# Two intermediate arrays laid out in longer runs in device memory, and one mask pass over both halves of the taps

## The chip, the cores and the metric

The kernel runs on one core of one Trainium2 chip. The metric is the device time of one execution in microseconds (us), as a median over runs. The chip's other cores do nothing here.

## The reference, cut to what matters

Eight images `x` of 256 channels by 128 by 128 pixels in fp32 go through two layers. The first layer is a convolution block, and its result is added to `x`:

```
h      = pw1_w @ x + pw1_b                          # 256 -> 256 channels, per pixel
mask   = top 128 of 256 channels by sigmoid(fc2(relu(fc1(mean(h)))))
h      = relu(h);  offsets = tanh(off_w @ mean(h) + off_b)
sel    = (h * mask)[:, :128]
outs   = [depthwise conv of sel with 3x3, 5x5 and 7x7 taps, scaled and shifted by the offsets]
y      = pw_w @ concat(outs) + pw_b + x             # 384 -> 256 channels, per pixel
```

The second layer projects `y` to 16 maps, takes their 2-D Fourier transform, raises or lowers frequencies by a histogram of their directions, transforms back, multiplies by a 256x16 matrix and adds `y`.

## The kernel before, in words

All five engines run hand-written programs that meet at counting semaphores; there is no scheduler, so the order of work is the order of the code. SP issues nearly all DMAs, in one queue and in program order. A loop over the eight images goes through these stages.

**Stage A.** `x` comes in 32 pieces of four image rows (`NCH`, 512 pixels of 256 channels, 512 KB each). TensorE makes `h`, ScalarE and VectorE split it into an fp16 high and an fp16 low half, and both stay on chip in `arena`. The histogram and the gains of the image before are worked out on the side.

**Stage B.** The small dense layers give the mask, the offsets and the taps.

**Stage C, the convolution.** One channel's image lies as 128 tiles (8 by 16 pixels each). For each of the 128 channels TensorE multiplies it by a table of shifted taps, in nine matmuls (line 1331). The tables are made four channels at a time: ScalarE copies the high halves of the taps out of PSUM (`high_taps`, line 625), VectorE subtracts for the low halves (`low_taps`, line 926), and then `place` multiplies the taps by 0/1 masks into the table, once for the high half and once for the low one: one operation over `mask1` (line 930) and two over `mask2` (line 935) each time. ScalarE copies a channel's three results (3 by 128 values in each of 128 partitions, `gst`, line 633), and SP stores them to the array `conv_out` in device memory, one DMA of 192 KB per channel (line 392). From the second image on, stage C also finishes the image before: SP loads `y` from the array `block_out` (line 347), TensorE makes the second layer's last product (line 1314), VectorE adds (`mix_add`, line 954), SP stores the output (line 354). A mix group of 512 pixels goes with every four channels. When 112 channels are stored, SP starts a read of their first tile row (line 417).

**Stage D, the block's result.** In 32 chunks of four image rows SP loads `x` again (line 290) and, for every two chunks, one row of tiles of all 128 channels from `conv_out` (`load_g`, line 442: channels are the partitions, 8 runs of 1536 bytes in each, 1536 KB). Two buffers `gl` take these reads in turn, and a read waits for `glo_done`, that is until GpSimd has done with the buffer. ScalarE converts a chunk to fp16 (line 654), GpSimd subtracts for the low half (line 543), TensorE multiplies (line 1386), VectorE adds bias and `x` (line 986) and SP stores `y` to `block_out` (line 448).

**Stage E** makes the first half of the transform. After the last image a final stage does the second layer's last product for image 8 alone.

In device memory the two arrays are laid out so that a stored run is this long:

```
g_dram = nc.dram_tensor("conv_out", [P, NTX, NTY, 2, OUT3 // 2], F32, kind="Internal").ap()   # 1536 bytes per tile
y_dram = nc.dram_tensor("block_out", [KH, P, PIX], F32, kind="Internal").ap()                 # 2048 bytes per piece
```

Of the kernel before, what the change touches and what calls it, by code (L numbers as in the profile page):

```python
# [13 lines left out]
P = 128  # L14
# [7 lines left out]
GST = 8  # L22
# [34 lines left out]
HB = 2 * NOH  # L57
WORK5 = 2 * 16 * NBINS
PW_SCALE = 64.0
# [12 lines left out]
def build(nc, t):  # L72
    with ExitStack() as ctx:
# [77 lines left out]
        wtap = work5[:, 0:TAPS]  # L151
        vlo = work5[:, TAPS:TAPS + VCH * VEL].rearrange("p (c f) -> p c f", c=VCH)
        assert TAPS + VCH * VEL <= pwm_at
        vhi = [work3[:, 2 * G + i * VCH * VEL:2 * G + (i + 1) * VCH * VEL].rearrange("p (c f) -> p c f", c=VCH) for i in range(2)]
        assert 2 * G + 2 * VCH * VEL <= t3
# [9 lines left out]
        xr2 = [sb(f"xr{i}", [P, KH, 2 * CHUNK]) for i in range(XSLOTS // 2)]  # L165
        xr = [xr2[s // 2][:, :, (s % 2) * CHUNK:(s % 2 + 1) * CHUNK] for s in range(XSLOTS)]
# [3 lines left out]
        gst += [yst2[:, i * OUT3:(i + 1) * OUT3] for i in range(4)]  # L170
        tap_sum = [spare[:, 0:TAPS0], yst2[:, 0:TAPS - TAPS0]]
        pwT = spare[:, TAPS0:TAPS0 + 3 * C].rearrange("p (q c) -> p q c", q=3)
# [57 lines left out]
        conv_ready, conv_out = sem("conv_ready"), sem("conv_out")  # L230
        g_out = [sem(f"g_out{s}") for s in range(GST)]
        g_in = [sem(f"g_in{s}") for s in range(2)]
# [52 lines left out]
        def _(sp):  # L285
            def load_x(n, phase, j, s):
                sp.wait_ge(x_used, n * XQ + j * 4 + (phase * NCH + (1 + s if phase else 2 * (s // 2) + 2)))
                sp.sem_inc(passed["sp"], 1)
                src = x_in_d[bass.ds(n, 1), :, :, bass.ds((j * 4 + s) * CHUNK, CHUNK)].rearrange("n h p x -> p (n h) x")
                sp.dma_start(xr[s], src).then_inc(x_in[s], 16)  # L290

# [49 lines left out]
            def load_y(n, j, s, free):  # L341
                if free:
                    sp.wait_ge(out_done[s], (n - 1) * OI + j * 16)
                else:
                    sp.wait_ge(x_used, n * XQ + j * 4 + (NCH + 1 + s))
                sp.sem_inc(passed["sp"], 1)
                sp.dma_start(xr[s], y_dram[:, :, bass.ds((j * 4 + s) * CHUNK, CHUNK)].rearrange("h p x -> p h x"))\
                    .then_inc(x_in[s], 16)
# [40 lines left out]
            def conv_group(n, j, g, slots):  # L389
                for s in slots:  # L390
                    sp.wait_ge(conv_out, n * P + j * 16 + (4 * g + s + 1 + CR))
                    sp.dma_start(g_dram[bass.ds(j * 16 + (4 * g + s), 1)].rearrange("c x y h f -> (c x y) (h f)"),  # L392
                                 gst[4 * (g % 2) + s])\
                        .then_inc(g_out[4 * (g % 2) + s], 16)

            def phase_c(n, mix):
# [14 lines left out]
                for g in range(4):  # L411
                    groups(J4 - 1, g, 1 if g else 2)
                    if g == 1:
                        for s in range(GST):
                            sp.wait_ge(g_out[s], n * GI + 16 * (EARLY // GST + 1))
                            sp.sem_inc(passed["sp"], 1)
                        sp.dma_start(gl[0][0:EARLY], g_dram[0:EARLY, :, 0, :, :])\
                            .then_inc(g_early, 16)
                if mix:
                    mix_group(n, J4 - 1, 3, False, False)  # L420

            def phase_d(n):
                for s in range(GST):
                    sp.wait_ge(g_out[s], n * GI + 16 * (P // GST + 1))
                    sp.sem_inc(passed["sp"], 1)
# [24 lines left out]

                sp.dma_start(gl[0][EARLY:P], g_dram[EARLY:P, :, 0, :, :]).then_inc(g_in[0], 16)
                for s in range(2):
# [98 lines left out]
        def _(act):  # L551
            S = nc.scalar
            for s in range(GST):
                act.sem_inc(g_out[s], 16)
# [72 lines left out]
            def conv_block(n, jj, i, more):  # L627
                for g in range(4):
                    for s in range(4):
                        act.wait_ge(conv_ready, n * P + jj * (2 * CB) + (i * CB + 4 * g + s + 1 + CY))  # L630
                        slot = 4 * (g % 2) + s
                        act.wait_ge(g_out[slot], n * GI + jj * 64 + (i * 32 + 16 * (g // 2 + 1)))
                        S.copy(gst[slot].rearrange("p (g e s) -> p g e s", e=2, g=GROUPS), conv_groups(ps[s][:, 0:OUT3]))\  # L633
# [15 lines left out]
            def phase_d(n):  # L649

                def convert(j, s):
                    act.wait_ge(g_in[s // 2], n * (16 * J4) + j * 16 + 16)
                    act.wait_ge(pw_ready, n * NCH + j * 4 + (s + 1))
                    S.copy(tiles(gh[s % 2]), gl[s // 2][:, :, s % 2, :]).then_inc(gh_done, 1)  # L654
# [12 lines left out]

                act.wait_ge(g_early, n * 16 + 16)
                act.sem_inc(passed["act"], 1)
# [68 lines left out]
        def _(dve):  # L738
# [189 lines left out]
            def place(i, h, v):  # L928

                V.tensor_tensor(toep[i][:, h, :, 0:T1].rearrange("p c (e f) -> p c e f", e=3),  # L930
                                v.unsqueeze(2).to_broadcast([P, VCH, 3, VEL]),
                                k["mask1"][:].unsqueeze(1).to_broadcast([P, VCH, 3, VEL]), ALU.mult)
                ins = None
                for u in range(2):
                    ins = V.tensor_tensor(  # L935
                        toep[i][:, h, :, T1 + u * 2 * UDE:T1 + (u + 1) * 2 * UDE].rearrange("p c (e f) -> p c e f", e=2),
                        v[:, :, u * DOWN:u * DOWN + UDE].unsqueeze(2).to_broadcast([P, VCH, 2, UDE]),
                        k["mask2"][:, u].unsqueeze(1).to_broadcast([P, VCH, 2, UDE]), ALU.mult)
# [693 lines left out]
```

## Time and profile before

| | |
|---|---|
| Median of three runs | 4520.72 us (4514.58 to 4525.01) |
| The profiled execution's own time | 4516.34 us |
| Its span in the trace | 4514.5 us |
| Busy share of the span: PE / DVE / ACT / POOL | 84% / 73% / 62% / 34% |
| DMA moved | 1186.40 MB in 736261 packets, 263 GB/s over the span |
| Largest DMA issues | 512 loads of `x`, 256 stores and 256 loads of `block_out`, 1024 stores and 136 reads of `conv_out` |

The page's busy shares are means over stages that have different limits, so they don't say what a change in one stage is worth. A share of the DMA engines near 1.0 in a stretch means that the 16 engines always had a packet in work there; it can stand above 1.0, because packets are counted from start to end and neighbours overlap a little.

### The profile page before, as it was taken

To read this page: it belongs to the slowest core of one execution; us is meant where nothing else is said; L and a number is where in the kernel's file an instruction comes from. 1 tells how busy PE (TensorE), PEld (TensorE's weight loads), DVE (VectorE), ACT (ScalarE), POOL (GpSimd) and SP (SyncE) were. 2 spreads that over 40 slices of the span, in tenths; PEclk is the share of its full clock that TensorE was granted. 3 is DMA by queue.
4 is the path that set the end of the run, shared out by engine and by line. 5 is a ranking of instruction groups with operands and counts; after the bars stand their busy time and mean duration, and the time that the engine had idled before them with its cause. 6 is when DMAs were issued, how large, how long until landed. Compare 5 with 4: busy or idle time off the path is not lost.

```text
span 4514.5 us, 105038 instructions
## 1 busy us (share of the span) xinstructions
PE 3797.3 (84%) x31008; PEld 2497.5 (55%) x31008; DVE 3282.4 (73%) x5949; ACT 2786.7 (62%) x4521; POOL 1535.9 (34%) x1416
## 2 busy tenths in 40 slices
PE   8789979899797997979979789798897888887962
PEld 5674557545575455744567445673466735566440
DVE  6786679666796767966779567895669955797653
ACT  6677657575575755756657566576656666665730
POOL 1337213371143702436024450335403262133710
PEclk9899999899899998989989999899998999999975
DMA  5369639995499955999459984699747997389939
GB/s 173 117 194 384 239 106 314 326 392 187 126 335 334 371 172 151 333 339 352 155 175 335 346 326 143 209 342 355 288 141 232 343 364 259 121 279 331 383 140 304
DMA packets 736261, 1186.40 MB, mean 263 GB/s; under 512 B 120574, under 2 KB 386223, under 8 KB 735952
## 3 DMA queue, kind: packets, MB, share of 16 engines
q1 hardware_dynamic: 686800, 1144.60, 73.4%
q0 software_dynamic: 49152, 37.87, 3.8%
q8 instruction: 171, 2.80, 0.3%
q14 instruction: 138, 1.13, 0.1%
HBM read 666.27 MB, written 478.15 MB: 253 GB/s over the span
## 4 chain that ended last, share of the span: by engine, by line
issue 27%; PE 26%; DVE 18%; POOL 14%; DMA 5%; SPq 5%; ACT 3%; DVEq 1%; POOLq 0%; ACTq 0%
POOL work L543 13%; PE ps L1331 5%; PE ps L1243 5%; DVE work L930 5%; PE ps L1227 3%; DVE work L935 2%; SPq L392 2%; DVE work L781 2%; DMA work<-conv_out 2%; PE ps L1232 2%; PE ps L1250 2%; PE ps L1386 1%; DVE xr L954 1%; ACT side L605 1%; DMA out<-xr 1%
## 5 line engine op out<-in xcount | busy, mean ns | idle before, releaser
L1331 PE MATMUL ps<-work,arena 128*128 128x384 f16 x3072 | 1047.1, 341 | 119.3 <-DVE work L935 57.3
L508 POOL DMA_DIRECT2D ends<-arena x384 | 209.5, 547 | 2016.5 <-DVE arena L790 1185.0
L1386 PE MATMUL ps<-work,pwh 128*128 128x512 f16 x3072 | 736.4, 384 | 185.1 <-issue 124.4
L1331 PE MATMUL ps<-work,side 128*128 128x224 f16 x3072 | 807.5, 263 | 2.1 <-ACT side L605 0.7
L1331 PE MATMUL ps<-work,ends 128*128 128x192 f16 x3072 | 765.7, 249 | 0.0
L986 DVE SCALAR_TENSOR_TENSOR yst<-ps,xr 128x512 f32<-128x512 f32 x512 | 329.9, 686 | 551.7 <-PE ps L1386 290.4
L930 DVE TENSOR_TENSOR work<-work,k_mask 128x2304 f16<-128x2304 f16 x512 | 691.7, 1351 | 5.1 <-PE ps L1331 1.4
L1386 PEld LDWEIGHTS ps<-work,pwh 128*128 128x128 f16 x3072 | 284.4, 98 | 609.8 <-issue 308.5
L543 POOL TENSOR_TENSOR work<-arena,work 128x1536 f16<-128x1536 f32 x128 | 425.7, 3327 | 551.9 <-ACT work L654 551.8
L1331 PEld LDWEIGHTS ps<-work,arena 128*128 (+1 forms) x3072 | 442.4, 144 | 255.4 <-issue 228.8
L543 POOL TENSOR_TENSOR work<-work 128x1536 f16<-128x1536 f32 x128 | 432.3, 3377 | 170.9 <-ACT work L654 170.9
L1331 PEld LDWEIGHTS ps<-work,ends 128*128 128x128 f16 x3072 | 441.9, 144 | 67.5 <-issue 10.0
L524 POOL DMA_DIRECT2D ends<-arena x768 | 453.8, 592 | 42.4 <-issue 7.4
L633 ACT COPY work<-ps 128x384 f32<-128x384 f32 x512 | 245.4, 483 | 353.6 <-PE ps L1331 317.2
L1331 PEld LDWEIGHTS ps<-work,side 128*128 128x128 f16 x3072 | 455.5, 148 | 10.4 <-issue 9.8
L605 ACT COPY side<-arena 64x1920 f16 (+1 forms) x256 | 458.2, 1796 | 4.6
L992 DVE TENSOR_TENSOR arena<-yst,arena 128x1024 f16<-128x1024 f32 x256 | 455.6, 1780 | 1.0 <-ACT arena L659 0.9
L781 DVE TENSOR_TENSOR work<-xr,work 128x512 f16<-128x512 f32 x512 | 329.5, 686 | 113.4 <-ACT work L572 112.1
L954 DVE TENSOR_TENSOR xr<-ps,xr 128x512 f32<-128x512 f32 x512 | 327.7, 681 | 94.0 <-PE ps L1314 93.8
L1243 PE MATMUL ps<-w1h,work 128*128 128x128 f16 x4096 | 394.7, 222 | 0.0
L1386 PE MATMUL ps<-work,pwl 128*128 128x512 f16 x1536 | 380.7, 384 | 0.0
L572 ACT ACTIVATE work<-xr 128x512 f16<-128x512 f32 x512 | 315.4, 620 | 79.0 <-DMA xr<-in_x 36.6
(202 smaller groups left out, 6682.5 us busy)
## 6 DMA issues: line engine op xcount, KB each, us to landing
xr<-in_x SPq DMA_DIRECT2D x512, 512.0 KB, 7.5
block_out<-yst SPq DMA_DIRECT2D x256, 512.0 KB, 6.8
xr<-block_out SPq DMA_DIRECT2D x256, 512.0 KB, 6.0
out<-xr SPq DMA_DIRECT2D x256, 512.0 KB, 5.0
conv_out<-work SPq DMA_DIRECT2D x512, 192.0 KB, 4.7
conv_out<-yst SPq DMA_DIRECT2D x512, 192.0 KB, 4.6
work<-conv_out SPq DMA_DIRECT2D x64, 1536.0 KB, 9.8
arena<-conv_out SPq DMA_DIRECT2D x56, 1536.0 KB, 9.6
```

The costliest lines, as they stand in the source:

```text
L524: pool.dma_start(corners[q0:q0 + n_p:TX, tx, to:to + RUN], block[p0:p0 + n_p:TX, sx, at:at + RUN])\
L543: PL.tensor_tensor(tiles(glo[s % 2]), gl[s // 2][:, :, s % 2, :], tiles(gh[s % 2]), ALU.subtract).then_inc(glo_done, 1)
L572: ins = S.activation(xh[s % 2][:, h, :].rearrange("p (t r x) -> p t r x", t=4, r=TY), xr_tiles(s)[:, h], ACT.Identity, accum_out=xs[:, h, ...
L605: S.copy(rows[p, x, to:to + RUN], block[p, x, at:at + RUN]).then_inc(side_done[i], 1)
L781: ins = V.tensor_tensor(low, xr_tiles(s)[:, h], high, ALU.subtract)
L930: V.tensor_tensor(toep[i][:, h, :, 0:T1].rearrange("p c (e f) -> p c e f", e=3), v.unsqueeze(2).to_broadcast([P, VCH, 3, VEL]), k["mask1"] ...
L954: ins = V.tensor_tensor(xr[g][:, h, :], ps[4 + h][:, :], xr[g][:, h, :], ALU.add)
L986: ins = V.scalar_tensor_tensor(out=yst[g][:, h, :], in0=ps[2 * g + h][:, :], scalar=1.0 / (PW1_SCALE * PW_SCALE), in1=xr[s][:, h, :], op0= ...
L992: V.tensor_tensor(y_hl[1][s % 2], yst[s % 2], y_hl[0][s % 2], ALU.subtract).then_inc(yl_done, 1)
L1243: mm = T.matmul(ps[2 + g][:, r * P:(r + 1) * P], part[g][:, h, r * P:(r + 1) * P], w[:, h, 0:P], start=False, stop=(r == ROWS - 1 and h == ...
L1331: return T.matmul(out, lhs, rhs, start=start, stop=stop, skip_group_check=True)
L1386: mm = T.matmul(ps[2 * g + h][:, :], w[:, q, h * P:(h + 1) * P], parts[d][:, 2 - q if g else q], start=(i == 0 and q == 0), stop=(i == 2 a ...
```

## The change

There are three edits.

1. `block_out` gets the shape [32, 128, 1024]: one partition's 2 by 512 values of a piece lie together, 4096 bytes. The SBUF side of these DMAs is made contiguous as well: in stages C and D a slot of `xr` is one half of its buffer (`xr_flat`), while stage A's loads keep the old interleaved view (`xa`).
2. `conv_out` gets the shape [64, 8, 16, 2, 2, 192]: two channels of a pair lie side by side in each tile, so that one store writes both, 3072 bytes per partition, 384 KB. It waits for the second channel's copy. A read that has the channels as partitions must now take even and odd channels apart: each `load_g` is two DMAs of 64 partitions, every second partition each; the early read of 112 channels is two of 56, and the read of the last 16 is two of 8.
3. `place` masks both halves in three operations in place of six. The high and low taps of four channels now lie side by side (`vhl`), in `work3` and in `work5` in turn; the buffer `work5` grows by 384 elements for it.

```diff
-        vlo = work5[:, TAPS:TAPS + VCH * VEL].rearrange("p (c f) -> p c f", c=VCH)
-        vhi = [work3[:, 2 * G + i * VCH * VEL:2 * G + (i + 1) * VCH * VEL].rearrange("p (c f) -> p c f", c=VCH) for i in range(2)]
+        both = [work3[:, 2 * G:2 * G + 2 * VCH * VEL], work5[:, TAPS:TAPS + 2 * VCH * VEL]]
+        vhl = [v.rearrange("p (k f) -> p k f", k=2 * VCH) for v in both]
+        vhi, vlo = ([v[:, h * VCH:(h + 1) * VCH, :] for v in vhl] for h in range(2))
...
-        g_dram = nc.dram_tensor("conv_out", [P, NTX, NTY, 2, OUT3 // 2], F32, kind="Internal").ap()
-        y_dram = nc.dram_tensor("block_out", [KH, P, PIX], F32, kind="Internal").ap()
+        g_dram = nc.dram_tensor("conv_out", [P // 2, NTX, NTY, 2, 2, OUT3 // 2], F32, kind="Internal").ap()
+        y_dram = nc.dram_tensor("block_out", [NCH, P, KH * CHUNK], F32, kind="Internal").ap()
...
             def conv_group(n, j, g, slots):
-                for s in slots:
-                    sp.wait_ge(conv_out, n * P + j * 16 + (4 * g + s + 1 + CR))
-                    sp.dma_start(g_dram[bass.ds(j * 16 + (4 * g + s), 1)].rearrange("c x y h f -> (c x y) (h f)"),
-                                 gst[4 * (g % 2) + s])\
-                        .then_inc(g_out[4 * (g % 2) + s], 16)
+                pair = slots[0] // 2
+                sp.wait_ge(conv_out, n * P + j * 16 + (4 * g + slots[1] + 1 + CR))
+                sp.dma_start(g_dram[bass.ds(j * 8 + (2 * g + pair), 1)].rearrange("c x y b h f -> (c x y) (b h f)"),
+                             gst_pair[2 * (g % 2) + pair]).then_inc(g_out[2 * (g % 2) + pair], 16)
...
-                    sp.dma_start(gl[i], g_dram[:, :, bass.ds(j * 2 + i, 1), :, :].rearrange("c x y h f -> c x (y h) f"))\
-                        .then_inc(g_in[i], 16)
+                    for b in range(2):
+                        sp.dma_start(gl[i][b:P:2], g_dram[:, :, bass.ds(j * 2 + i, 1), b, :, :].rearrange("c x y h f -> c x (y h) f"))\
+                            .then_inc(g_in[i], 16)
...
-                    sp.dma_start(y_dram[:, :, bass.ds((j * 4 + s) * CHUNK, CHUNK)].rearrange("h p x -> p h x"),
-                                 yst[s % 2]).then_inc(y_out[s % 2], 16)
+                    sp.dma_start(y_dram[bass.ds(j * 4 + s, 1)].rearrange("c p x -> (c p) x"),
+                                 yst2[:, s % 2 * KH * CHUNK:(s % 2 + 1) * KH * CHUNK]).then_inc(y_out[s % 2], 16)
...
-                V.tensor_tensor(vlo, v_at, vhi[i], ALU.subtract).then_inc(v_low, 1)
+                V.tensor_tensor(vlo[i], v_at, vhi[i], ALU.subtract).then_inc(v_low, 1)
...
-                place(i, 0, vhi[i])
-                place(i, 1, vlo).then_inc(t_ready, 1)
+                place(i).then_inc(t_ready, 1)
```

On VectorE one step of stage C, four channels with a mix group, stood like this before (`work` is the table and the taps, `k_mask` the masks, `psv` the taps in PSUM, `xr` the mix group):

```order
L930 TENSOR_TENSOR work<-work,k_mask 128x4x576
L935 TENSOR_TENSOR work<-work,k_mask 128x4x112 x2
L930 TENSOR_TENSOR work<-work,k_mask 128x4x576
L935 TENSOR_TENSOR work<-work,k_mask 128x4x112 x2
L924 ISA
L925 REGISTER_ALU
L926 TENSOR_TENSOR work<-psv,work 128x768
L950 REGISTER_ALU
L954 TENSOR_TENSOR xr<-ps,xr 128x512 x2
```

With the change the same step on VectorE is this:

```order
L937 TENSOR_TENSOR work<-work,k_mask 128x8x576
L942 TENSOR_TENSOR work<-work,k_mask 128x8x112 x2
L930 ISA
L931 REGISTER_ALU
L932 TENSOR_TENSOR work<-psv,work 128x768
L956 REGISTER_ALU
L960 TENSOR_TENSOR xr<-ps,xr 128x512 x2
```

Six masking operations have become three with twice the elements, and nothing else has moved in the step.

In SP's queue four chunks of stage D's loop held these DMAs before (`arena` and `work` are the two buffers `gl`):

```order
L448 DMA block_out<-yst 128x2x512
L440 ISA
L442 ISA
L442 DMA arena<-conv_out 128x8x384
L287 REGISTER_ALU
L290 ISA
L290 DMA xr<-in_x 128x2x512
```

With the change the same place in SP's queue holds these:

```order
L453 DMA block_out<-yst 128x1024
L444 ISA
L447 ISA
L447 DMA arena<-conv_out 64x8x384
L447 ISA
L447 DMA arena<-conv_out 64x8x384
L292 REGISTER_ALU
L295 ISA
L295 DMA xr<-in_x 128x2x512
```

The one read of 128 partitions has become two of 64, behind the same wait; the store of `y` has half as many runs.

At the end of stage C, where the early read is issued, SP's queue held these rows before (`out` is the kernel's output):

```order
L392 DMA conv_out<-yst 128x384
L415 ISA
L417 DMA arena<-conv_out 112x8x384
L391 REGISTER_ALU
L392 DMA conv_out<-work 128x384
L391 REGISTER_ALU
L392 DMA conv_out<-work 128x384
L352 REGISTER_ALU
L354 ISA
L354 DMA out<-xr 128x2x512
```

With the change they are these:

```order
L397 DMA conv_out<-yst 128x768
L419 ISA
L422 DMA arena<-conv_out 56x8x384 x2
L396 REGISTER_ALU
L397 DMA conv_out<-work 128x768
L357 REGISTER_ALU
L359 ISA
L359 DMA out<-xr 128x2x512
```

Two stores have become one, and the early read has become two reads of 56 partitions.

## Rows read from the trace of the kernel before

**Rows 1.** Windows, five stages: busy PE, PEld, DVE, ACT, POOL; clock, DMA share, GB/s.

```profile
2160.00:2260.00 100.00, 96.05 (x899) 58.34 (x899) 74.13 (x229) 63.25 (x176) 0.00 (x0) 1.00 0.47 151
170.00:320.00 150.00, 143.98 (x1337) 129.79 (x1336) 144.63 (x212) 124.22 (x180) 62.16 (x108) 0.99 0.58 182
2400.00:2500.00 100.00, 89.83 (x762) 73.54 (x761) 98.36 (x151) 67.52 (x98) 33.53 (x59) 0.98 1.03 345
2530.00:2670.00 140.00, 132.74 (x976) 61.37 (x975) 92.60 (x113) 104.22 (x117) 98.06 (x30) 0.99 1.03 380
4400.00:4500.00 100.00, 29.19 (x58) 3.89 (x58) 36.07 (x56) 0.00 (x0) 0.00 (x0) 0.50 0.95 306
```

**Rows 2.** VectorE's timeline in stage C, one step: start us, us, instruction.

```profile
2404.54 1.35 DVE L930 TENSOR_TENSOR work<-work,k_mask 128x2304 f16<-128x2304 f16 x1
2405.81 0.69 DVE L935 TENSOR_TENSOR work<-work,k_mask 128x448 f16<-128x448 f16 x2
2406.41 1.35 DVE L930 TENSOR_TENSOR work<-work,k_mask 128x2304 f16<-128x2304 f16 x1
...
2408.40 0.96 DVE L926 TENSOR_TENSOR work<-psv,work 128x768 f16<-128x768 f32 x1
...
2410.47 1.35 DVE L930 TENSOR_TENSOR work<-work,k_mask 128x2304 f16<-128x2304 f16 x1
```

**Rows 3.** The page's costliest groups: busy us, mean ns of one.

```profile
L930 DVE TENSOR_TENSOR work<-work,k_mask 128x2304 f16<-128x2304 f16 x512 | 691.7, 1351 | 5.1 <-PE ps L1331 1.4
```

**Rows 4.** SP's timeline in stage D: two reads into the same buffer, four chunks apart.

```profile
2591.67 0.61 SPq L442 DMA_DIRECT2D arena<-conv_out  x1
...
2610.26 0.61 SPq L442 DMA_DIRECT2D arena<-conv_out  x1
```

**Rows 5.** DMA view, stage D, 2591.67 to 2610.26 us, those four chunks.

```profile
DMA packets 4259, 7.34 MB, mean 395 GB/s; under 512 B 161, under 2 KB 2209, under 8 KB 4259
```

**Rows 6.** DMA view, 2527 to 2530 us: a 128-partition read of `conv_out`.

```profile
DMA packets 745, 1.14 MB, mean 382 GB/s; under 512 B 6, under 2 KB 726, under 8 KB 745
```

**Rows 7.** SP's timeline at stage C's end: the early read of 112 partitions.

```profile
2502.06 0.72 SPq L417 DMA_DIRECT2D arena<-conv_out  x1
```

**Rows 8.** DMA view, 2505 to 2509 us: that early read's packets.

```profile
DMA packets 679, 1.05 MB, mean 261 GB/s; under 512 B 7, under 2 KB 665, under 8 KB 678
...
q1 hardware_dynamic: 678, 1.04, 101.3%
```

**Rows 9.** DMA views of the first and the last image's early read, 320:324, 4150:4154 us.

```profile
DMA packets 586, 0.90 MB, mean 225 GB/s; under 512 B 0, under 2 KB 586, under 8 KB 586
...
DMA packets 701, 1.07 MB, mean 267 GB/s; under 512 B 7, under 2 KB 701, under 8 KB 701
```

**Rows 10.** DMA view, 2675.5 to 2677.5 us: one store of `y` alone, 2048-byte runs.

```profile
DMA packets 272, 0.52 MB, mean 262 GB/s; under 512 B 16, under 2 KB 16, under 8 KB 272
...
q1 hardware_dynamic: 272, 0.52, 68.0%
```

**Rows 11.** DMA view, 208 to 210 us: stores of `conv_out`, 1536-byte runs.

```profile
DMA packets 241, 0.32 MB, mean 161 GB/s; under 512 B 32, under 2 KB 241, under 8 KB 241
...
q1 hardware_dynamic: 241, 0.32, 44.0%
```

**Rows 12.** DMA view, 3780.2 to 3782.2 us: loads of weights, 4096-byte runs.

```profile
DMA packets 212, 0.80 MB, mean 401 GB/s; under 512 B 16, under 2 KB 16, under 8 KB 212
...
q1 hardware_dynamic: 212, 0.80, 104.2%
```

**Rows 13.** Waits: engine, line, for whom, us in total, times, longest.

```profile
POOL work L543 <- ACT work L654: 722.7, 248, 53.0
...
ACT work L654 <- DMA arena<-conv_out: 244.9, 64, 15.1
...
ACT work L654 <- DMA work<-conv_out: 120.9, 56, 3.2
...
ACT work L633 <- DMA conv_out<-work: 33.7, 29, 2.4
```

More of the change, by code:

```diff
@@ L57 @@
 HB = 2 * NOH
-WORK5 = 2 * 16 * NBINS
+WORK5 = 2 * 16 * NBINS + 384
 PW_SCALE = 64.0
@@ L165, in build @@
         xr2 = [sb(f"xr{i}", [P, KH, 2 * CHUNK]) for i in range(XSLOTS // 2)]
-        xr = [xr2[s // 2][:, :, (s % 2) * CHUNK:(s % 2 + 1) * CHUNK] for s in range(XSLOTS)]
+        xa = [xr2[s // 2][:, :, (s % 2) * CHUNK:(s % 2 + 1) * CHUNK] for s in range(XSLOTS)]
+        xr_flat = [xr2[s // 2].rearrange("p h x -> p (h x)")[:, (s % 2) * KH * CHUNK:(s % 2 + 1) * KH * CHUNK] for s in range(XSLOTS)]
+        xr = [v.rearrange("p (h x) -> p h x", h=KH) for v in xr_flat]
         yst2 = sb("yst", [P, 2 * KH * CHUNK])
@@ L170, in build @@
         gst += [yst2[:, i * OUT3:(i + 1) * OUT3] for i in range(4)]
+        gst_pair = [work2[:, gst0 + 4 * OUT3 * q:gst0 + 4 * OUT3 * (q + 1)].bitcast(F32) for q in range(2)]
+        gst_pair += [yst2[:, 2 * q * OUT3:2 * (q + 1) * OUT3] for q in range(2)]
         tap_sum = [spare[:, 0:TAPS0], yst2[:, 0:TAPS - TAPS0]]
@@ L230, in build @@
         conv_ready, conv_out = sem("conv_ready"), sem("conv_out")
-        g_out = [sem(f"g_out{s}") for s in range(GST)]
+        g_out = [sem(f"g_out{q}") for q in range(GST // 2)]
         g_in = [sem(f"g_in{s}") for s in range(2)]
@@ L289, in load_x @@
                 src = x_in_d[bass.ds(n, 1), :, :, bass.ds((j * 4 + s) * CHUNK, CHUNK)].rearrange("n h p x -> p (n h) x")
-                sp.dma_start(xr[s], src).then_inc(x_in[s], 16)
+                sp.dma_start(xr[s] if phase else xa[s], src).then_inc(x_in[s], 16)
             for name in FIRST:
@@ L413, in phase_c @@
                     if g == 1:
-                        for s in range(GST):
+                        for s in range(GST // 2):
                             sp.wait_ge(g_out[s], n * GI + 16 * (EARLY // GST + 1))
                             sp.sem_inc(passed["sp"], 1)
-                        sp.dma_start(gl[0][0:EARLY], g_dram[0:EARLY, :, 0, :, :])\
-                            .then_inc(g_early, 16)
+                        for b in range(2):
+                            sp.dma_start(gl[0][b:EARLY:2], g_dram[0:EARLY // 2, :, 0, b, :, :]).then_inc(g_early, 16)
                 if mix:
@@ L422, in phase_d @@
             def phase_d(n):
-                for s in range(GST):
+                for s in range(GST // 2):
                     sp.wait_ge(g_out[s], n * GI + 16 * (P // GST + 1))
@@ L441, in load_g @@
                         sp.sem_inc(passed["sp"], 1)
-                    sp.dma_start(gl[i], g_dram[:, :, bass.ds(j * 2 + i, 1), :, :].rearrange("c x y h f -> c x (y h) f"))\
-                        .then_inc(g_in[i], 16)
+                    for b in range(2):
+                        sp.dma_start(gl[i][b:P:2], g_dram[:, :, bass.ds(j * 2 + i, 1), b, :, :].rearrange("c x y h f -> c x (y h) f"))\
+                            .then_inc(g_in[i], 16)
                 def store_y(j, s):
@@ L447, in store_y @@
                     sp.sem_inc(passed["sp"], 1)
-                    sp.dma_start(y_dram[:, :, bass.ds((j * 4 + s) * CHUNK, CHUNK)].rearrange("h p x -> p h x"),
-                                 yst[s % 2]).then_inc(y_out[s % 2], 16)
-                sp.dma_start(gl[0][EARLY:P], g_dram[EARLY:P, :, 0, :, :]).then_inc(g_in[0], 16)
+                    sp.dma_start(y_dram[bass.ds(j * 4 + s, 1)].rearrange("c p x -> (c p) x"),
+                                 yst2[:, s % 2 * KH * CHUNK:(s % 2 + 1) * KH * CHUNK]).then_inc(y_out[s % 2], 16)
+                for b in range(2):
+                    sp.dma_start(gl[0][EARLY + b:P:2], g_dram[EARLY // 2:P // 2, :, 0, b, :, :]).then_inc(g_in[0], 16)
                 for s in range(2):
@@ L552, in _ @@
             S = nc.scalar
-            for s in range(GST):
+            for s in range(GST // 2):
                 act.sem_inc(g_out[s], 16)
@@ L631, in conv_block @@
                         slot = 4 * (g % 2) + s
-                        act.wait_ge(g_out[slot], n * GI + jj * 64 + (i * 32 + 16 * (g // 2 + 1)))
+                        act.wait_ge(g_out[slot // 2], n * GI + jj * 64 + (i * 32 + 16 * (g // 2 + 1)))
                         S.copy(gst[slot].rearrange("p (g e s) -> p g e s", e=2, g=GROUPS), conv_groups(ps[s][:, 0:OUT3]))\
@@ L651, in convert @@
                 def convert(j, s):
-                    act.wait_ge(g_in[s // 2], n * (16 * J4) + j * 16 + 16)
+                    act.wait_ge(g_in[s // 2], n * (32 * J4) + j * 32 + 32)
                     act.wait_ge(pw_ready, n * NCH + j * 4 + (s + 1))
@@ L666, in add_bias @@
                                      bias=k["pwb"][:, h:h + 1]).then_inc(xb_done, 1)
-                act.wait_ge(g_early, n * 16 + 16)
+                act.wait_ge(g_early, n * 32 + 32)
                 act.sem_inc(passed["act"], 1)
@@ L925, in low_taps, with place @@
                 dve.wait_ge(t_ready, n * NV + k + CV)
-                V.tensor_tensor(vlo, v_at, vhi[i], ALU.subtract).then_inc(v_low, 1)
[L928 to L932, printed above, removed]
+                V.tensor_tensor(vlo[i], v_at, vhi[i], ALU.subtract).then_inc(v_low, 1)
+            def place(i):
+                table = toep[i].rearrange("p h c f -> p (h c) f")
+                V.tensor_tensor(table[:, :, 0:T1].rearrange("p k (e f) -> p k e f", e=3),
+                                vhl[i].unsqueeze(2).to_broadcast([P, 2 * VCH, 3, VEL]),
+                                k["mask1"][:].unsqueeze(1).to_broadcast([P, 2 * VCH, 3, VEL]), ALU.mult)
                 ins = None
```

10 lines of the change are left out of this document (5 added, 5 removed).

## The prediction

> **What bounds the kernel now.** I read the windows of each stage first, because the page's busy shares are means over stages with different limits. In stage A TensorE is busy 96 of 100 us and the DMA engines less than half of the time [rows 1]; the change touches only how a slot of `x` is viewed there, so nothing is expected of it. In stage C VectorE is busy 98.4 of 100 us and the DMA engines are full as well (share 1.03 at 345 GB/s); TensorE has a tenth of its time free. Even the first image, which has no mix groups, has VectorE busy for 144.6 of 150 us, with a DMA share of only 0.58. So VectorE sets the pace of stage C, and the DMA engines come close behind it. In stage D neither VectorE (92.6 of 140 us) nor GpSimd (98.1) nor ScalarE (104.2) is full, TensorE is nearly so, and the DMA engines are full at 380 GB/s [rows 1].
>
> The waits say the same of stage D: ScalarE waits 244.9 + 120.9 us for reads of `conv_out`, and GpSimd waits 722.7 us for ScalarE (a part of it at the stage's start) [rows 13]. The reader is to see a loop there: a read fills a buffer, ScalarE converts, GpSimd subtracts, and that frees the buffer for the read after next. SP's timeline gives its length: two reads into the same buffer are issued at 2591.67 and 2610.26 us, 18.59 us for four chunks [rows 4]. In that time 7.34 MB move at 395 GB/s [rows 5]: two reads of 1.573 MB, and four loads and four stores of 0.524 MB. The stage's pace is what the DMA engines deliver, so whatever changes the speed of these reads changes the time, 64 times (8 images, 8 such periods each).
>
> **The change part by part.** *Masking.* In the timeline of a step one L930 starts 1.27 us before what follows, and two L935 take 0.60 us, 0.30 us each [rows 2]. That is 0.97 us for 1856 elements, 0.523 ns each, and leaves 0.30 - 448 x 0.523 ns = 0.066 us that an operation costs whatever its size. A step loses three operations and no elements: 0.20 us of the 5.93 us from one step to the next (2404.54 to 2410.47). There are 512 / 2 = 256 steps [rows 3], hence 51 us. It counts in full if VectorE goes on to set the pace; the lower bound is nothing, if the full DMA engines take over. Here the durations mislead: L930 lasts 1351 ns [rows 3], but its successor starts 0.08 us before it ends. The Trainium skill ("VectorE: DVE Perf Modes", the section on the TRN2 errata) gives a fixed part of 151 cycles at 0.96 GHz, 157 ns per operation; the duration agrees with it, (1152 + 151) / 0.96 = 1357 ns, and 768 operations fewer would save 121 us by it. The starts, which include the overlap, give 51.
>
> *Longer runs.* A store of `y` alone took 68.0% of 2 us on 16 engines, 21.8 us of engine time for 256 packets: 85 ns per 2048 bytes [rows 10]. Stores of `conv_out` took 44.0%, 14.1 us for 209 packets: 67 ns per 1536 bytes [rows 11]. 512 bytes cost 18 ns, so 67 - 3 x 18 = 13 ns belong to the packet and not to its bytes. Loads in runs of 4096 bytes took 104.2%, 33.3 us for 196 packets: 170 ns, twice 85, no gain at all [rows 12]. So a packet saved is worth between 0 and 13 ns. The store of `y` saves 128 of them per chunk: 0 to 0.10 us over 16 engines; I take 0.06 us, in the middle, 15 us for 256 chunks. In stage C the loads of `block_out` and the paired stores save as much and more, but VectorE sets the pace there: nothing counted. The final stage's 32 loads: 2 us. The pairs' cost is that a first channel's store starts one channel (1.5 us) later, and ScalarE needs the slot eight channels on. Today it waits 33.7 us in all for such stores [rows 13]; taken as unchanged, with up to 20 us more as the bound.
>
> *The reads of `conv_out`.* Their runs stay 1536 bytes long, since one channel of a pair is wanted per partition; what is new is that a DMA fills 64 partitions, every second one. No such transfer stands in the trace. The two nearest rows are reads of the same array in the same runs. One that fills 128 partitions moves 382 GB/s [rows 6]. The early read, issued at 2502.06 us [rows 7], fills 112, and while its packets are nearly all that is in work (658 of 679 are of 1536 bytes) the engines are full, 101.3%, but move only 261 GB/s [rows 8]. That is 64.8 us of engine time for 671 packets, 97 ns each. Every image shows this dip; the first is at 225 GB/s and the last at 267 [rows 9]. Other stores are few in it, and the runs and strides in device memory are those of the fast read. What differs is which partitions one DMA fills, and a transfer that does not fill all 128 in one go is slowed by a third. I read this as engines that meet on the same way into SBUF, and 64 partitions at a step of two bring them together at least as much: half of the partitions, 16 engines still. The upper bound is no slowing, 382; the lower is that two engines always share one way, half of it, 191. I take 246, the middle of 225 and 267, because the early read is the nearer row: the same array, also less than 128 partitions.
>
> In a four-chunk period the reads' 3.146 MB take 3.146 / 0.382 = 8.24 us now and all else 18.59 - 8.24 = 10.35. At 246 GB/s the reads take 12.79, at 267 11.78, at 225 13.98. The period grows by 4.55 us (3.54 to 5.74), and 64 of them by 291 us (227 to 367). No other engine covers that, since the reads are what stage D waits for. SP's part, one more issue of some 0.6 us per read, is hidden: one read's issue is followed by the next only 9 us later.
>
> The Trainium skill ("SBUF — State Buffer", the section on the DMA port swizzle, and "DMA: Bandwidth & Descriptors", the rules for kernel authors) says that a DMA's rate goes with how many of SBUF's 16 ports it reaches, 27.2 GB/s each, and advises one transfer of 128 partitions in place of two of 64. Every second partition touches all the ports, so by the letter nothing would be lost; if only eight were in use at a time, 218 GB/s, an estimate from that page would be about 4845 us. The early read agrees in direction; no run here yet shows a step of two.
>
> *At the stage's start* the early read becomes two of 56 partitions and the late one two of 8. The early read is slow today already, and the late one has a sixteenth of the channels; counted as nothing.
>
> **The sum.** 4516.3 (the profiled execution) - 51 - 15 - 2 + 291 = 4739 us; the median stands 4 us above that execution, inside the runs' spread. I forecast 4740 us, 5% slower. With the reads at 267 GB/s and all gains it is 4675; at 225 and without VectorE's gain 4866.
>
> **The rivals.** *The split reads run like whole ones.* Then only the gains are left: 4516 - 68 = 4448 us, faster. For it: every second partition may be spread over the engines as evenly as 128 in a row, while 112 do not divide like that. Against it: the one partial transfer that is large enough to judge is slow in all eight images. It decides at the rate where 64 periods lose what the rest gains: 68 / 64 = 1.06 us, so 3.146 MB in 9.30 us, 338 GB/s. *Two engines always share.* At 191 GB/s the period grows by 8.23 us: 4516 - 68 + 527 = 4975 us. For it: a step of two leaves half of the partitions; against it: four loads and four stores stand between the reads, and engines drift apart on them. *The DMA engines take over stage C.* Masking gains nothing then, 4790 us. For it: share 1.03 there; against it: the stores and loads shrink there too, and the first image had VectorE as the bound with the share at 0.58.
>
> **How the numbers follow.** Forecast (reads at 225 to 267 GB/s, VectorE's gain kept) 0.52; stage C without a gain 0.14; always shared 0.10; unslowed reads 0.24. With 10 us more from the runs at the low end and 20 us of waits for pairs at the high end the first two reach from 4660 to 4890 us, which is the likeliest case's own range. The last case must be partly inside, so the range is 4440 to 4890 us. A difference under 0.2%, 9 us, can hardly be told from no change here. Faster 0.23, same 0.03 (reads close to 338 GB/s), slower 0.74.
>
> **What the profile of the changed kernel would show.** Masking: L937 and L942 in the timeline, a step of 5.73 us in place of 5.93. Runs: some 605 thousand packets in place of 736 (1024 stores of 128 and twice 256 transfers of 256 packets are halved), and a `y` store alone at under 68% of 2 us. Reads: in stage D windows a DMA share still at 1.0 but 300 to 330 GB/s, a period near 23 us, and longer waits of ScalarE for `conv_out`. Wrong would be a stage D still at 380 GB/s, which makes the first rival right. A granted clock below 0.99 in stage D, as in the final stage with its idle TensorE (0.50 [rows 1]), would push the time above the range.

## The result and the profile after

The changed kernel took 4454.45 us (median of four runs, 4451.56 to 4457.95) beside 4521.04 us of the kernel before on the same chip: ratio 0.9862, 95% interval 0.9849 to 0.9874, so 1.4% faster where 5% slower was forecast. The first rival's time, 4448 us, came out within 6 us, though not all of its terms did. The profiled execution's span fell from 4514.5 to 4453.9 us, by 60.6. In the trace the convolution's matmuls reach, from first to last, over 153.6 us in the first image (before 158.4) and over 182.7 us in the mean of the other seven (before 189.6): 4.8 + 7 x 6.9 = 53 us lie in stage C. The rest is thin: from stage D's last matmul to the next stage C 0.8 us less in the mean of seven, and 1.8 us less at the end; the other kernels scatter there by as much.

The windows answer to [rows 1]: the first image's stage C, a later stage C, and stage D (PE, PEld, DVE, ACT, POOL busy; clock, DMA share, GB/s).

```profile
170.00:320.00 150.00, 145.29 (x1372) 133.61 (x1371) 140.40 (x123) 125.63 (x184) 62.28 (x108) 0.99 0.56 187
2380.00:2460.00 80.00, 75.44 (x646) 61.48 (x645) 79.45 (x85) 58.06 (x85) 31.15 (x54) 1.00 1.02 359
2500.00:2640.00 140.00, 131.49 (x1000) 61.65 (x999) 96.75 (x117) 105.64 (x118) 99.24 (x30) 1.00 1.00 373
```

In stage C VectorE is busy 79.45 of 80 us, and the DMA engines move 359 GB/s where they moved 345. Stage D still moves 373 GB/s, where 300 to 330 were forecast. VectorE's timeline shows a step of stage C, to be held against [rows 2] (start us, us, instruction):

```profile
2408.82 2.55 DVE L937 TENSOR_TENSOR work<-work,k_mask 128x4608 f16<-128x4608 f16 x1
2411.29 1.15 DVE L942 TENSOR_TENSOR work<-work,k_mask 128x896 f16<-128x896 f16 x2
2412.48 0.96 DVE L932 TENSOR_TENSOR work<-psv,work 128x768 f16<-128x768 f32 x1
2413.35 1.28 DVE L960 TENSOR_TENSOR xr<-ps,xr 128x512 f32<-128x512 f32 x2
2414.55 2.55 DVE L937 TENSOR_TENSOR work<-work,k_mask 128x4608 f16<-128x4608 f16 x1
```

From 2408.82 to 2414.55 us it is 5.73 us, the pitch that was forecast. SP's timeline in stage D shows two reads into one buffer, four chunks apart, as in [rows 4]:

```profile
2554.22 1.36 SPq L447 DMA_DIRECT2D arena<-conv_out  x2
...
2572.93 1.37 SPq L447 DMA_DIRECT2D arena<-conv_out  x2
```

The period is 18.71 us, not 23. The DMA view of 2491.5 to 2494 us, where the split reads are nearly alone, answers to [rows 6]:

```profile
DMA packets 582, 0.87 MB, mean 348 GB/s; under 512 B 17, under 2 KB 576, under 8 KB 582
...
q1 hardware_dynamic: 582, 0.87, 99.3%
```

348 GB/s is above the 338 at which the prediction let the change turn from loss to gain. In the eight images the 2.5 us in which these reads are most nearly alone show 315 to 389 GB/s, 359 in the mean; whole reads before showed 364 to 385. The early read, now of twice 56 partitions, is no faster than the one in [rows 8]; this is 2469 to 2474 us, where 658 of the 748 packets are of its 1536 bytes:

```profile
DMA packets 748, 1.18 MB, mean 237 GB/s; under 512 B 23, under 2 KB 681, under 8 KB 748
...
q1 hardware_dynamic: 748, 1.18, 103.7%
```

### The profile page after: what moved, and what is told of

It is laid out like the page before. It is cut to its first block, busy times and chain, and to the rows that moved or that the text cites. A ratio compares the mean times of both kernels' runs of the same rounds, so it can differ in the third digit from the quotient of the medians.

```text
span 4453.9 us, 102753 instructions
## 1 busy us (share of the span) xinstructions
PE 3777.1 (85%) x31008; PEld 2490.7 (56%) x31008; DVE 3242.9 (73%) x5181; ACT 2779.6 (62%) x4521; POOL 1535.3 (34%) x1416
## 4 chain that ended last, share of the span: by engine, by line
issue 28%; PE 26%; DVE 20%; POOL 15%; DMA 5%; ACT 3%; SPq 2%; DVEq 1%; POOLq 0%; ACTq 0%
POOL work L549 13%; PE ps L1249 5%; DVE work L937 5%; PE ps L1337 5%; PE ps L1233 3%; DVE work L942 3%; DVE xr L960 2%; DVE work L787 2%; PE ps L1256 2%; PE ps L1238 2%; DMA work<-conv_out 2%; PE ps L1392 1%; ACT side L611 1%; PE ps L1245 1%; DMA out<-xr 1%
## 5 line engine op out<-in xcount | busy, mean ns | idle before, releaser
L937 DVE TENSOR_TENSOR work<-work,k_mask 128x4608 f16<-128x4608 f16 x256 | 652.8, 2550 | 4.0 <-PE ps L1337 0.3
L998 DVE TENSOR_TENSOR arena<-yst,arena 128x1024 f16<-128x1024 f32 x256 | 468.5, 1830 | 0.5 <-ACT arena L665 0.5
```

What stands on the lines that cost most here:

```text
L937: V.tensor_tensor(table[:, :, 0:T1].rearrange("p k (e f) -> p k e f", e=3), vhl[i].unsqueeze(2).to_broadcast([P, 2 * VCH, 3, VEL]), k["mas ...
L998: V.tensor_tensor(y_hl[1][s % 2], yst[s % 2], y_hl[0][s % 2], ALU.subtract).then_inc(yl_done, 1)
```

## The experiments

Each ran beside the kernel before on its own chip, and is given as a ratio to that, with its 95% interval. "Stage C" below is the first to the last convolution matmul, in the mean of images 2 to 8 (before 189.6, change 182.7 us).

**The three edits apart.** The diff of each is the part of the change that its expectation names. The mask edit alone (`mask_only`):

> Edit 3 alone: both halves of the taps masked in three operations, both arrays laid out as before. Theory A (VectorE's operations are the whole gain): 51 us by the prediction's pitch, up to 60 by the shorter stage C of the changed kernel, so about 4465 us; seven images' stage C shorter by 6 to 7 us each, the DMA share in stage C still about 1.03. Theory B (the DMA engines take over stage C at share 1.03, and it took the longer runs to let VectorE's gain through): under 30 us, about 4495, and VectorE idle for some 5 of 100 us in stage C.

Measured: 0.9989 (0.9980 to 0.9998), 5 us. Its first image gains all that the whole change gains there, 158.4 to 153.6 us, but stage C of the others stays at 188.9 us. Theory A fell; the sizes of Theory B came out, and its cause is taken up below. The windows and the waits of its stage C, 2380 to 2480 us, show what VectorE's time turned into:

```profile
2380.00:2480.00 100.00, 87.92 (x747) 72.16 (x746) 92.33 (x98) 68.24 (x97) 41.41 (x72) 0.97 1.01 330
```

```profile
PE ps L1315 <- DMA work<-enhanced: 14.0, 5, 4.3
...
ACT work L634 <- DMA conv_out<-work: 11.2, 6, 3.4
```

VectorE is busy 92.3 us, TensorE waits for loads and ScalarE for stores. Both loads and stores are issued from SP's queue, and in these lines its timeline has no pause over 0.4 us (the longest in 2390 to 2490 us is 0.6):

```profile
2419.74 1.22 SPq L355 DMA_DIRECT2D out<-xr  x1
2421.32 0.70 SPq L348 DMA_DIRECT2D xr<-block_out  x1
2422.37 0.84 SPq L339 DMA_DIRECT2D work<-enhanced  x1
2423.31 0.72 SPq L340 DMA_DIRECT2D work<-enhanced  x1
2424.29 1.02 SPq L393 DMA_DIRECT2D conv_out<-work  x2
2425.56 1.14 SPq L393 DMA_DIRECT2D conv_out<-yst  x2
2427.10 0.38 SPq L355 DMA_DIRECT2D out<-xr  x1
```

The waits of SP's queue say the same. In 2380 to 2480 us of the kernel before, and in 2390 to 2490 us of this one, that list is empty: SP never waits for work. In the first image of the kernel before, 200 to 300 us, which has no mix groups to load and store, it waits 48.9 of 100 us:

```profile
SPq L392 <- ACT yst L633: 29.1, 24, 2.0
SPq L392 <- ACT work L633: 19.8, 30, 1.8
```

In 2360 to 2460 us of the changed kernel it waits 13.0 of 100 us:

```profile
SPq L351 <- DMA out<-xr: 7.2, 11, 1.1
SPq L397 <- ACT work L639: 5.6, 5, 1.4
SPq L397 <- ACT yst L639: 0.2, 1, 0.2
```

Two bounds at one pace suggest themselves for stage C, VectorE and SP's issues; the runs below test it. A late load also costs more than the wait for it. In the mask edit's kernel TensorE waited 4.26 us for one, and within a microsecond its granted clock fell to the lower of its two levels (0.50, 1.2 GHz); these are the wait and the stretches before and after the fall:

```profile
2405.15 0.59 PE L1315 MATMUL ps<-work,wol 48*128 48x512 f16 x2 [4.26 <-DMA work<-enhanced]
```

```profile
2400.00:2406.00 6.00, 1.74 (x12) 0.98 (x11) 3.61 (x5) 2.86 (x5) 0.00 (x0) 0.98 0.97 328
2406.00:2409.00 3.00, 3.00 (x15) 2.27 (x14) 2.29 (x3) 1.05 (x2) 0.00 (x0) 0.50 0.81 247
```

The clock's share of what the waits cost was not parted from them. The other two edits alone, `blockout_only` and `pairs_only`:

> Edit 1 alone: the array for y in runs of 4096 bytes. Theory A: VectorE sets stage C and a loop of waits stage D, so no difference, within 5 us of before, the period of four chunks in stage D still 18.6 to 18.8 us. Theory B (packets cost time in both stages): 15 to 30 us faster. The prediction had 17 us for these runs.

Measured: 0.9984 (0.9975 to 0.9994), 7 us, with stage C at 189.6 and stage D's chunks as long as before. Its interval, some 3 to 11 us, lies between Theory A's 5 us and the 15 us at which B began; nothing of it shows in stage D.

> Edit 2 alone: conv_out stored by pairs, read by two transfers of 64 partitions. Theory A (a read of every second partition runs at full rate): within 5 us of before; period in stage D 18.6 to 18.8 us. Theory B (the reads lose something and edit 1 makes up for it): 10 to 60 us slower, the period 0.2 to 0.9 us longer. The prediction had 291 us slower.

Measured: 0.9970 (0.9958 to 0.9982), 13 us faster, outside both ranges. The split reads cost nothing, as Theory A has it, and most of the gain lies behind stage C: stage D's first matmul comes 14.3 us after the last of the convolution, in the mean of seven images, before 16.2. Stage C is 189.0 us with VectorE full (2390 to 2490 us):

```profile
2390.00:2490.00 100.00, 90.77 (x778) 73.96 (x777) 99.34 (x153) 71.37 (x101) 37.01 (x64) 1.00 1.01 344
```

SP, which never waited there before, now waits 22.5 of the same 100 us. So this edit frees SP, and VectorE still sets the pace:

```profile
SPq L394 <- ACT work L636: 11.5, 8, 2.1
SPq L394 <- ACT yst L636: 9.5, 9, 1.5
SPq L348 <- DMA out<-xr: 1.5, 2, 0.8
```

Edits 1 and 3 together (`mask_blockout`), and edits 2 and 3 (`mask_pairs`):

> Edits 3 and 1 without the pairs: a candidate that keeps the reads whole. Theory A: as the mask edit alone, about 4460 us, and within 5 us of the whole change. Theory B (the split reads or the wait for the second channel cost something in the whole change): faster than the whole change by 10 to 30 us, under 4445 us.

Measured: 0.9984 (0.9976 to 0.9993), stage C 188.5 us: neither theory; the mask edit brings as little here as alone.

> Edits 3 and 2, without edit 1. The mask edit alone gave 0.1%, the pairs alone 0.3%, so stage C has a second bound beside VectorE, at the same pace. Theory P (the pairs lift that bound): about 4455 us, all of the whole change's gain, stage C of images 2 to 8 near 182.6 us in place of 189. Theory Q (it takes both layouts): 4475 to 4500 us, stage C at 185 to 188 us.

Measured: 0.9870 (0.9854 to 0.9886), the whole gain of the change, stage C 183.3 us. Theory P holds: 5 us and 13 us alone, 59 together, since each edit lifts one of two bounds.

**Packets or issues.** The pairs halve both for the stores. Two kernels, both with the mask edit and without edit 1, set them apart. In `mask_pairs_2dma` the runs are long and the issues many:

```diff
-                sp.dma_start(g_dram[...].rearrange("c x y b h f -> (c x y) (b h f)"),
-                             gst_pair[2 * (g % 2) + pair]).then_inc(g_out[2 * (g % 2) + pair], 16)
+                for odd in range(2):
+                    sp.dma_start(g_dram[...].rearrange("c x y b h f -> (c x y) (b h f)")[odd:P:2],
+                                 gst_pair[2 * (g % 2) + pair][odd:P:2]).then_inc(g_out[2 * (g % 2) + pair], 16)
```

> As the run with edits 3 and 2, but each pair is stored by two DMAs of every second partition: runs of 3072 bytes as in the change, and as many issues in SP's queue as before (four per step). Theory packets (stage C is held by what the DMA engines pay per packet): like the run with one DMA per pair, about 4455 us. Theory issues (stage C is held by SP's queue, whose issues follow each other without a gap in the run of the mask edit alone): no better than the mask edit alone, about 4505 us.

Measured: 1.0076 (1.0058 to 1.0094), stage C 192.0 us, longer than with the mask edit alone; SP's queue lists no wait in 2390 to 2490 us. The longer runs brought nothing here, which speaks against Theory packets. The issues are as many but not as cheap: in the first image a store's issue takes 0.51 us in the mean, with the mask edit alone 0.37. Why a store from 64 partitions takes longer to issue is open. In `mask_short_1dma` the runs are short and the issues few:

```diff
+                sp.dma_start(g_dram[bass.ds(j * 16 + (4 * g + 2 * pair), 2)].rearrange("c x y h f -> (x y) c (h f)"),
+                             gst_pair[2 * (g % 2) + pair].rearrange("p (b f) -> p b f", b=2)).then_inc(...)
```

> Edit 3, the arrays laid out as before, but two channels stored by one DMA of 256 runs of 1536 bytes: half of the issues, as many packets as before, reads of 128 partitions as before. Theory packets: no better than the mask edit alone, about 4505 us. Theory issues: about 4455 us, as the whole change.

Measured: 0.9903 (0.9886 to 0.9920), stage C 185.1 us. Of the 5.6 us per image between the mask edit alone (188.9) and with the pairs (183.3), 3.8 come with fewer issues, so Theory issues holds for two thirds. SP waits again here, 11.8 of 100 us in 2370 to 2470 us. The other 1.8 us go with TensorE's clock: of images 2 to 8 the one with a granted clock of 1.00 takes 183.3 us, as with the pairs, and the six at 0.98 or 0.99 take 183.6 to 186.8. These are the second and the fifth image, each from 20 us after its stage's start (186.7 and 183.3 us in all):

```profile
689.00:856.00 167.00, 154.92 (x1304) 126.08 (x1302) 159.88 (x170) 114.85 (x169) 62.16 (x108) 0.98 1.03 342
2319.00:2482.00 163.00, 149.36 (x1289) 123.40 (x1288) 158.15 (x169) 113.97 (x167) 62.17 (x108) 1.00 1.03 347
```

With the pairs six of the seven stand at 1.00, in the whole change all seven. Whether the longer runs are what spares TensorE these falls is not shown. Nor are issues quite apart from the DMA engines: in the mask edit's kernel a store's issue takes 0.37 us in the mean in the first image (DMA share 0.64) and 0.52 in the others (1.01 or 1.02; 2.7 at the most), so the engines' backlog may reach SP through it.

**An issue's price.** One line puts two more issues into each step, of the kernel before (`before_tiny`) and of the change (`after_tiny`):

```diff
             def conv_group(n, j, g, slots):
+                sp.dma_start(note[bass.ds(n, 1), bass.ds(j * 16 + (4 * g + slots[0]), 1)].rearrange("n c f -> (n c) f"),
+                             k["b1col"][0:1, :]).then_inc(noted, 16)
```

> The kernel before with one DMA of 8 bytes more ahead of each pair of stores in stage C, two per step of four channels, into an array that nobody reads. Bytes and packets are as good as unchanged. Theory issues (SP's queue sets stage C of images 2 to 8; its waits there sum to 0 in 100 us): each issue costs 0.33 to 0.57 us, the range of one store's issue, so 0.7 to 1.1 us per step, 224 steps, 150 to 260 us slower; the first image's stage C, where SP's queue has room, stays at 158 us. Theory packets (the DMA engines' packets or bytes set it): within 10 us of before.

Measured: 1.0227 (1.0210 to 1.0244), 102 us slower. Stage C is 202.0 us, and the first image's is 158.0. That is (202.0 - 189.6) / 64 = 0.19 us an issue, for 8 bytes, while the DMA share falls below that of before (2460 to 2560 us):

```profile
2460.00:2560.00 100.00, 85.47 (x720) 70.44 (x718) 89.55 (x137) 60.38 (x91) 31.07 (x54) 0.97 0.97 311
```

Theory issues holds and its price was too high. A tiny DMA's own issue is 0.26 us in SP's timeline at the median, and as much again passes before the next one. That only 0.19 us is left of this goes with the stores' issues, which take 0.42 us in the mean of images 2 to 8 where they took 0.53 before. TensorE's granted clock, 0.92 to 0.95 in these stages (before 0.98 to 1.00), may have a part in the loss; the edit touches nothing but SP's queue, so that is where it starts.

> The changed kernel with the same two DMAs of 8 bytes per step. SP waits there 13.0 of 100 us in stage C, 0.74 us per step of 5.73 us. Theory issues: 0.7 to 1.1 us more per step, of which 0.74 us find room, so 0 to 80 us slower than the changed kernel (4450 to 4535 us), and clearly less of a loss than the same edit to the kernel before. Theory packets: within 10 us of the changed kernel.

Measured: 0.9947 (0.9928 to 0.9966), 0.86% above the changed kernel, some 38 us; the profiled execution, at the low end of the runs, has stage C at 184.8 us. That is some three eighths of the loss before, within the range that SP's spare time foretold.

**What makes a read slow.** Stage D's reads in two halves of neighbouring partitions, the late read of 16 in two of 8 (`split_halves`), and the reads cut to the early read's 112 (`reads_112`), both on the kernel before:

```diff
+                    for c in (slice(0, P // 2), slice(P // 2, P)):
+                        sp.dma_start(gl[i][c], g_dram[c, :, bass.ds(j * 2 + i, 1), :, :].rearrange("c x y h f -> c x (y h) f"))\
+                            .then_inc(g_in[i], 16)
```

> The kernel before with each read of conv_out in stage D as two DMAs of 64 neighbouring partitions, 0 to 63 and 64 to 127; nothing else. In the pairs edit alone reads of every second partition ran at full rate (period of four chunks still 18.7 us). Theory ways (a transfer is slow where its 16 shares of partitions fall on fewer ways into SBUF): 1536-byte packets of these reads near the early read's 97 ns and above in place of 69, the period 22 to 24 us, some 4730 to 4850 us. Theory divisible (only counts like 112 and 56, which do not divide evenly, are slow): like before, within 10 us. Theory place (the early read is slow because of what goes on at the end of stage C): like before, within 10 us.

Measured: 1.0959 (1.0940 to 1.0977), 4948 us. (4948 - 4516) / 64 = 6.7 us per period, and the reads move half of what whole ones do. This is 2807 to 2811 us, reads alone:

```profile
DMA packets 546, 0.81 MB, mean 204 GB/s; under 512 B 16, under 2 KB 546, under 8 KB 546
```

```diff
+                    c = slice(0, EARLY if free else P)
-                    sp.dma_start(gl[i], g_dram[:, :, bass.ds(j * 2 + i, 1), :, :].rearrange("c x y h f -> c x (y h) f"))\
+                    sp.dma_start(gl[i][c], g_dram[c, :, bass.ds(j * 2 + i, 1), :, :].rearrange("c x y h f -> c x (y h) f"))\
```

> The kernel before with stage D's reads of conv_out cut to 112 partitions after the first of each buffer; the last 16 channels are left as they were (an eighth of the reads is left out). Theory ways (112 partitions make 16 shares of 7, which fall across the ways into SBUF): 2.75 MB per period at the early read's 246 GB/s, 11.2 us in place of 8.24, the period 21.6 us, about 4700 us. Theory place (the early read is slow through what goes on at the end of stage C): 2.75 MB at 382 GB/s, a period at or under 18.6 us, 4450 to 4516 us.

Measured: 1.0463 (1.0433 to 1.0493), 4714 us, though an eighth of the bytes is left out. The reads make up most of 2708 to 2713 us, 681 of 808 packets:

```profile
DMA packets 808, 1.28 MB, mean 256 GB/s; under 512 B 13, under 2 KB 694, under 8 KB 808
```

Theory place falls in both: 112 partitions are as slow in the middle of stage D as at the end of stage C. Theory divisible falls with the halves, since 64 divides evenly. Theory ways is left; at 112 its size came out, in halves the loss was larger than its 4730 to 4850 us. The ways themselves are inferred from the rates: which engine writes where is in no trace here.

The Trainium skill ("SBUF — State Buffer", the section on the DMA port swizzle) says that partitions 0 to 63 reach eight of sixteen ports, 218 GB/s at most. The 204 GB/s agree, and so do the 348 GB/s of every second partition, which by its table touches all sixteen. By the same count 112 partitions touch all sixteen too, and there the trace disagrees: 256 GB/s.

**Stage D's pace.** `after_half_x` loads half of `x` in stage D, `after_half_pool` halves GpSimd's subtraction:

```diff
+                    sp.dma_start(xr[s][:, 0, :], x_in_d[bass.ds(n, 1), 0, :, ...].rearrange("n p x -> p (n x)")).then_inc(x_in[s], 16)
```

> The changed kernel with only the first half of the channels of x loaded in stage D (the second half of a slot is left as it was): 1.05 MB less of the 7.34 MB in each period of four chunks, as many issues. Theory bytes (stage D's pace is what the DMA engines deliver, as the prediction had it): 2.7 us less of 18.7, 64 times, about 4285 us. Theory loop (read lands, ScalarE converts, GpSimd subtracts, buffer free): only what the read lands sooner, 0 to 60 us, 4395 to 4455 us.

Measured: 0.9810 (0.9793 to 0.9826), 0.53% or 23 us below the change, where bytes would have given 170.

```diff
+                        PL.tensor_tensor(tiles(glo[s % 2])[:, 0:NTX // 2], gl[s // 2][:, 0:NTX // 2, s % 2, :], ...)
```

> The changed kernel with GpSimd's subtraction in stage D over half of the columns only (the other half of the low block is left as it was); everything else, the DMAs too, unchanged. Theory loop (a buffer is free for the next read when GpSimd has done with it, so the read lands the sooner the shorter GpSimd takes): one subtraction takes 3.1 to 3.6 us, half of it some 1.6 us less, two per buffer; the period of 18.7 us for four chunks falls by 1.5 to 3 us, 64 times, 100 to 190 us faster than the changed kernel, unless TensorE, at 131.5 of 140 us, holds at some 6% less, 60 us faster. Theory bytes (the DMA engines at 373 GB/s set the pace): within 10 us of the changed kernel.

Measured: 0.9846 (0.9825 to 0.9866), not to be told from the change, though GpSimd is busy 47.81 of 140 us in place of 99.24:

```profile
2500.00:2640.00 140.00, 128.38 (x1009) 62.35 (x1006) 78.42 (x120) 104.11 (x116) 47.81 (x29) 1.00 0.99 371
```

Half of `x` came out as Theory loop has it, half of the subtraction as Theory bytes has it, so neither of the two carries stage D alone. With half of `x` the DMA share is down to 0.96:

```profile
2490.00:2620.00 130.00, 122.89 (x956) 59.27 (x955) 94.72 (x111) 100.03 (x113) 94.22 (x29) 1.00 0.96 335
```

In all three kernels TensorE is the compute engine nearest to full (131.49 of 140 us in the change, 122.89 of 130 here). No run shortened TensorE's work, so that it sets the pace, alone or with the DMA engines, is only argued.

**A version without the early read** (`after_no_early`):

```diff
-                        for b in range(2):
-                            sp.dma_start(gl[0][b:EARLY:2], g_dram[0:EARLY // 2, :, 0, b, :, :]).then_inc(g_early, 16)
...
-                    sp.dma_start(gl[0][EARLY + b:P:2], g_dram[EARLY // 2:P // 2, :, 0, b, :, :]).then_inc(g_in[0], 16)
+                    sp.dma_start(gl[0][b:P:2], g_dram[:, :, 0, b, :, :]).then_inc(g_in[0], 16)
```

> The changed kernel without the early read: the first row of tiles of all 128 channels is read by two transfers of every second partition, 64 each, when the last store has landed. Theory ways (the early read of twice 56 holds the DMA engines for some 6 us at 203 to 263 GB/s behind which the last stores wait, and the late read of twice 8 falls on few ways): the last stores land 3 to 5 us sooner and the whole read lands within 5 us, so the gap between stages C and D shrinks from 15.7 us by 2 to 5 us, 8 times, 15 to 40 us faster than the changed kernel, 4415 to 4440 us. Rival (the early read does what it is there for, seven eighths of the first read are out of the way): the gap grows by up to 4 us, 0 to 30 us slower.

Measured: 4440.72 us, 0.9823 (0.9808 to 0.9839), the fastest of all and 0.40% below the change. ScalarE's wait for the first read, first in the change, then here, shows it:

```profile
2489.02 1.47 ACT L660 CAST work<-arena 128x1536 f16<-128x1536 f32 x1 [13.61 <-DMA arena<-conv_out]
```

```profile
2477.62 1.47 ACT L654 CAST work<-arena 128x1536 f16<-128x1536 f32 x1 [11.77 <-DMA arena<-conv_out]
```

1.84 us less there; times eight, 15 us. Here the slow read that went ahead, with its late rest, cost more than it saved. Whether the gain comes from the early part, the late part of twice 8, or both, no run parts.

## Why the prediction was wrong

1. **The reads of `conv_out`, +291 us: the failed step.** "64 partitions at a step of two bring them together at least as much" was false. The price for shares that meet was sound where they do meet: 6.7 us a period in halves (8.23 was the lower bound's), and at 112 partitions 4714 us beside some 4700 worked out in the same way beforehand. But a transfer of every second partition is not such a case: 348 GB/s and a period of 18.71 us in place of the forecast 23. The prediction took "not all 128" for the cause, when the row showed only that 112 is slow.
2. **Masking, -51 us.** The pitch, taken from starts and not from durations, was right to the hundredth, 5.73 us, and stage C gave 53. The condition, that VectorE goes on to set the pace, was not met by this edit: alone it gave 5. The prediction looked for the second bound in the DMA engines, share 1.03, and found it there as a rival; what held was for the larger part SP's issuing, whose list of waits in stage C it did not read.
3. **"VectorE sets the pace there: nothing counted"** for the pairs in stage C. They are what lets the masking gain through. Two misses of opposite kind so left the sum of this stage right, by luck.
4. **Longer runs, -15 us in stage D.** Packets fell to 599 thousand, as forecast near 605, and the period stayed at 18.7 us. Edit 1 alone gave 7 us over the whole kernel, none of it in stage D. That the whole came within 6 us of the first rival's 4448 is luck in part, as these 15 us are in it.
5. **Stage D's pace as what the DMA engines deliver.** That holds where reads get slower, not where they get lighter: 14% fewer bytes gave 23 us, not 170.
6. **The stage's start, counted as nothing.** The change left that gap nearly as it was: from the last convolution matmul to stage D's first, 15.6 us in the mean of seven, before 16.2. In the first image it grew from 10.7 to 14.1 us, so over eight images the two nearly cancel.

## What to carry to other kernels

Before a faster engine is credited in full, list the waits of the queue that issues the DMAs in that stage: an empty list can mean a second bound at the pace of the busy engine, and two edits that each bring little can pay together. One slow transfer shows that its own shape is slow; a shape with another step or count is priced by a transfer of that shape, or by both ends with even chances. And a read that is sent ahead needs a price of its own: this one, with the late rest that it leaves, cost more than it saved.

## What the runs showed of the hardware

- Reads of one array in runs of 1536 bytes moved 382 GB/s into 128 partitions [rows 6], 348 into every second one and 204 into 64 neighbours. Stretches mostly of such reads showed 256 GB/s into 112 neighbours and 237 into twice 56 at a step of two.
- An issue from SP took 0.26 us for 8 bytes (median) and 0.33 to 3.0 us for a store of 192 KB. 64 more issues per image cost 0.19 us each in a stage with no wait in SP's queue.
- Four stores per step into runs of 3072 bytes, from 64 partitions each, held stage C longer than four into runs of 1536 bytes from 128 partitions, with the same bytes (192.0 beside 188.9 us); each took longer to issue (0.51 beside 0.37 us in the first image).
- After a wait of 4.26 us TensorE's granted clock fell from 2.4 to 1.2 GHz for some 3 us.
